# Feed forward and channel mixing written out block by block, with each block's norm placed between the next block's products

## The diff under test

Both stages are written out over the 8 blocks in place of the loops. In the feed forward the mean of block n-1 comes behind the first gate and up products of block n, and its variance behind the third; VectorE and ScalarE take their parts of that norm between the parts of block n. The first block's tokens are loaded ahead of the weights, TensorE waits for w2 only at the first down product, and the mixing's weights are loaded in this stage. In the mixing xk and xr have two buffers each and are made one block ahead; the mean of block n-1 comes behind the r product of block n, and its variance behind the v product. The diff, with the removed lines left out (the function before shows them):

```diff
@@ -77,10 +77,12 @@
             nc.all_engine_barrier()
         delta_rule(nc, io, ones)
         nc.all_engine_barrier()
...
+        with x_in_sbuf("x_last") as x, ExitStack() as last:
+            weights = [last.enter_context(nc.sbuf_tensor("mix_" + w, [P, KD, D], F32)) for w in ("wr", "wk", "wv")]
+            mu = last.enter_context(nc.sbuf_tensor("mu", [P, 2 * KD], F32))
+            delta_feed_forward(nc, io, x, list(zip(weights + [mu], ("mix_wr", "mix_wk", "mix_wv", "mu"))), ones)
             nc.all_engine_barrier()
...
+            channel_mix(nc, io, x, weights, mu, ones)
...
@@ -2002,7 +2004,7 @@
...
+def delta_feed_forward(nc, io, x, mix_weights, ones):
...
@@ -2013,37 +2015,39 @@
...
+        mid, x_old = sb("mid", [P, 2, KD, BLK]), sb("x_old", [P, 2, KD, BLK])
...
+        norm_w_in, up_in, down_in, mix_in, eps_ready, padded = (sem(n) for n in ("norm_w_in", "up_in", "down_in", "mix_in", "eps_ready", "padded"))
+        mid_in, x_in, sum_ready = ([sem(f"{n}{j}") for j in range(2)] for n in ("mid_in", "x_in", "sum_ready"))
...
         ctx.preset()
         with nc.Block() as block:
             @block.sync
             def _(sp):
...
+                def tokens_in(n):
+                    start = 2 * CH + n * BLK
+                    sp.dma_start(mid[:, n % 2], io["mid"][:, :, start + 2 * CH:start + 2 * CH + BLK]).then_inc(mid_in[n % 2], 16)
+                    sp.dma_start(x_old[:, n % 2], io["x2"][:, :, start:start + BLK]).then_inc(x_in[n % 2], 16)
+
+                sp.dma_start(norm_w[:], io["f_norm_w"]).then_inc(norm_w_in, 16)
+                tokens_in(0)
+                sp.dma_start(w1[:], io["f_w1"]).then_inc(up_in, 16)
+                sp.dma_start(w3[:], io["f_w3"]).then_inc(up_in, 16)
+                sp.dma_start(w2[:], io["f_w2"]).then_inc(down_in, 16)
+                tokens_in(1)
+                for dst, name in mix_weights:
+                    sp.dma_start(dst[:], io[name]).then_inc(mix_in, 16)
+                for n in range(2, BLOCKS):
+                    sp.wait_ge(sum_ready[n % 2], n // 2 + START)
+                    tokens_in(n)
+                sp.wait_ge(mix_in, 16 * len(mix_weights) + START)
 
             @block.gpsimd
             def _(pool):
@@ -2053,81 +2057,103 @@
 
             @block.tensor
             def _(pe):
...
                 rms.tensor_var(pe, 0, var_ps[:])
...
+                pe.wait_ge(up_in, 16 * 2 + START)
+                for n in range(BLOCKS):
+                    pe.wait_ge(y2_ready, KD * n + KD + START)
+                    for m in range(KF):
+                        c = KF * n + m
+                        if c >= 2:
+                            pe.wait_ge(hidden_ready, c - 1 + START)
+                        for w, dst, done in ((w1, gate_ps, gate_done), (w3, up_ps, up_done)):
+                            for k in range(KD):
+                                mm = nc.tensor.matmul(dst[m % 2][:], w[:, k, P * m:P * m + P], y2[:, k], start=(k == 0), stop=(k == KD - 1))
+                            mm.then_inc(done, 1)
+                        if n and m == 0:
+                            norm.tensor_mean(pe, z, z_ready, n, mean_ps[:])
+                        if n and m == 2:
+                            norm.tensor_var(pe, n - 1, var_ps[:])
+                    if n == 0:
+                        pe.wait_ge(down_in, 16 + START)
+                    for f in range(KF):
+                        pe.wait_ge(hidden_ready, KF * n + (f + 1) + START)
+                        if f == KF - 3 and n + 1 < BLOCKS:
+                            rms.tensor_var(pe, n + 1, var_ps[:])
+                        for m in range(KD):
+                            mm = nc.tensor.matmul(acc[m][:], w2[:, f, P * m:P * m + P], hidden[:, f], start=(f == 0), stop=(f == KF - 1))
+                    mm.then_inc(down_done, 1)
+                norm.tensor(pe, BLOCKS - 1, z, z_ready, BLOCKS, mean_ps[:], var_ps[:])
 
             @block.scalar
             def _(act):
                 act.wait_ge(eps_ready, 2 + START)
                 rms.scalar(act, 0, var_ps[:], mid[:, 0], mid_in[0], 16)
...
+                for n in range(BLOCKS):
+                    for m in range(KF):
+                        c = KF * n + m
+                        act.wait_ge(gate_done, c + 1 + START)
+                        if c >= 2:
+                            act.wait_ge(hidden_ready, c - 1 + START)
+                        nc.scalar.activation(silu[:, m % 2], gate_ps[m % 2][:], ACT.Silu).then_inc(silu_ready, 1)
+                        if n and m == 1:
+                            norm.scalar_square(act, n - 1)
+                        if n and m == 2:
+                            norm.scalar_std(act, n - 1, var_ps[:])
+                    if n + 1 < BLOCKS:
+                        rms.scalar(act, n + 1, var_ps[:], mid[:, (n + 1) % 2], mid_in[(n + 1) % 2], 16 * ((n + 1) // 2 + 1))
+                norm.scalar(act, BLOCKS - 1, var_ps[:])
 
             @block.vector
             def _(dve):
...
+                def prepare(n):
+                    dve.wait_ge(mid_in[n % 2], 16 * (n // 2 + 1) + START)
+                    rms.vector(dve, n, mid[:, n % 2], y2[:], mean_ps[:])
                     dve.wait_ge(rms.done, n + 1 + START)
                     for k in range(KD):
                         nc.vector.tensor_scalar(y2[:, k], y2[:, k], norm_w[:, k:k + 1], None, ALU.mult).then_inc(y2_ready, 1)
 
...
+                def hidden_sum(n):
+                    dve.wait_ge(down_done, n + 1 + START)
+                    dve.wait_ge(sum_ready[n % 2], n // 2 + 1 + START)
+                    for m in range(KD):
+                        last = nc.vector.tensor_tensor(z[:, m], acc[m][:], z[:, m], ALU.add)
+                    last.then_inc(z_ready, 1)
+
+                def centre(n):
+                    dve.wait_ge(z_ready, n + 1 + START)
+                    dve.wait_ge(norm.done, n + START)
+                    norm.vector_centre(dve, n, z, mean_ps[:])
+
+                def normed(n):
+                    start = (n // NBLK) * (PAD + T) + PAD + (n % NBLK) * BLK
+                    norm.vector_out(dve, n, norm.centre, x[:].rearrange("p k b t -> p k (b t)")[:, :, start:start + BLK])
+
+                prepare(0)
+                for n in range(BLOCKS):
+                    if n:
+                        hidden_sum(n - 1)
+                    for m in range(KF):
+                        c = KF * n + m
+                        dve.wait_ge(silu_ready, c + 1 + START)
+                        dve.wait_ge(up_done, c + 1 + START)
+                        nc.vector.tensor_tensor(hidden[:, m], up_ps[m % 2][:], silu[:, m % 2], ALU.mult).then_inc(hidden_ready, 1)
+                        if n and m == 0:
+                            centre(n - 1)
+                        if n and m == 2:
+                            normed(n - 1)
+                    dve.wait_ge(x_in[n % 2], 16 * (n // 2 + 1) + START)
+                    dve.wait_ge(norm.centre_ready, n + START)
+                    nc.vector.tensor_tensor(z[:], x_old[:, n % 2], mid[:, n % 2], ALU.add).then_inc(sum_ready[n % 2], 1)
+                    if n + 1 < BLOCKS:
+                        prepare(n + 1)
+                hidden_sum(BLOCKS - 1)
+                centre(BLOCKS - 1)
+                normed(BLOCKS - 1)
+
+
...
@@ -2136,123 +2162,132 @@
...
+        wr, wk, wv = weights
+        step = sb("mix_step", [P, KD, BLK])
+        xr2, xk2 = ([sb(f"{w}{j}", [P, KD, BLK]) for j in range(2)] for w in ("xr", "xk"))
...
         ctx.preset()
         with nc.Block() as block:
             @block.sync
             def _(sp):
...
+                for n in range(BLOCKS):
+                    sp.wait_ge(norm.done, n + 1 + START)
+                    sp.dma_start(io["out"][:, :, n // NBLK, (n % NBLK) * BLK:(n % NBLK + 1) * BLK], y[:, n % 2]).then_inc(stored[n % 2], 16)
                 for half in range(2):
...
+                    sp.wait_ge(stored[half], 16 * (BLOCKS // 2) + START)
 
             @block.gpsimd
             def _(pool):
                 nc.gpsimd.memset(norm.eps[:], 1e-5).then_inc(eps_ready, 1)
...
+                for n in range(BLOCKS):
+                    pool.wait_ge(relu_ready, n + 1 + START)
+                    nc.gpsimd.tensor_tensor(k_act[:], k_relu[:], k_relu[:], ALU.mult).then_inc(k_act_ready, 1)
 
             @block.tensor
             def _(pe):
...
+                def product(dst, w, src, done):
+                    for m in range(KD):
+                        for k in range(KD):
+                            mm = nc.tensor.matmul(dst[m][:], w[:, k, P * m:P * m + P], src[:, k], start=(k == 0), stop=(k == KD - 1))
+                    mm.then_inc(done, 1)
+
+                for n in range(BLOCKS):
+                    pe.wait_ge(xk_ready, KD * (n + 1) + START)
+                    pe.wait_ge(relu_ready, n + START)
+                    product(k_ps, wk, xk2[n % 2], k_done)
+                    pe.wait_ge(xr_ready, KD * (n + 1) + START)
```

(192 more changed lines are left out.)

11 lines of the change are left out of this document (1 added, 10 removed).

## The program it belongs to

```python
def rmsnorm(x, w):
    return x * jax.lax.rsqrt(jnp.mean(x * x, axis=-1, keepdims=True) + EPS) * w
...
            y = x + y @ out_w * gate
            y2 = rmsnorm(y, ff_norm_w)
            y = y + jax.nn.silu(y2 @ ff_w1) * (y2 @ ff_w3) @ ff_w2
...
            x_prev = jnp.concatenate([jnp.zeros((B, 1, C), x.dtype), x[:, :-1, :]], axis=1)
            xr = mu_r * x + (1.0 - mu_r) * x_prev
            xk = mu_k * x + (1.0 - mu_k) * x_prev
            r = jax.nn.sigmoid(jnp.einsum('btc,dc->btd', xr, W_r))
            k = jnp.einsum('btc,dc->btd', xk, W_k)
            k_act = jnp.square(jax.nn.relu(k))
            out = r * jnp.einsum('btc,dc->btd', k_act, W_v)
...
    x = _layernorm(x + _L1_attn_ref(...), axis=-1)
    x = _layernorm(x + _L1_ffn_ref(...), axis=-1)
```

## Where the time went without the edit

| | |
|---|---|
| time, median of 3 runs | 4791.67 us (4786.15 to 4791.99) |
| the profiled execution | 4790.4 us, span 4788.6 us |
| granted TensorE clock, mean over the span | 0.926 of full speed |
| busy over the span | PE 84%, DVE 49%, ACT 40%, POOL 30% |
| feed forward, 4083 to 4573 us of the span | 490 us, PE busy 409.99, DVE busy 158.36, granted clock 0.88 |
| mixing, 4573 to 4789 us of the span | 216 us, PE busy 133.59, DVE busy 103.43, granted clock 0.82 |

### Its profile

The page is one execution under the profiler, slowest core; times in us unless marked ns, Lnnn a source line. Parts: engine busy times, 40 slices in busy tenths (PEclk is TensorE's granted clock), DMA queues, the critical chain, the costliest instruction groups (busy, mean ns, idle before and its releaser), DMA issues. The chain is left out here.

```text
span 4788.6 us, 148745 instructions
## 1 busy us (share of the span) xinstructions
PE 4030.1 (84%) x66016; PEld 2688.9 (56%) x66017; DVE 2354.1 (49%) x3437; ACT 1907.8 (40%) x2815; POOL 1427.9 (30%) x1335
## 2 busy tenths in 40 slices
PE   8788798887698874999989998999989998788855
PEld 4333243332444543888878887888878887333322
DVE  4333343333311134666766666666766666233344
ACT  2222222222111112665666655665666665111122
POOL 0000000000210022665656565666656565000000
PEclk9998899888699997999999999999999999898988
DMA  3000000000401122000000000000000000100000
GB/s 117 3 0 0 0 16 3 0 0 0 188 15 32 36 68 85 7 11 10 10 9 9 10 10 11 7 10 10 11 8 10 10 11 9 54 18 26 5 16 26
DMA packets 76426, 105.53 MB, mean 22 GB/s; under 512 B 7424, under 2 KB 58432, under 8 KB 73536
## 3 DMA queue, kind: packets, MB, share of 16 engines
q1 hardware_dynamic: 65600, 74.07, 4.5%
q10 hardware_dynamic: 7168, 14.17, 0.8%
q0 software_dynamic: 3072, 8.39, 0.5%
HBM read 68.69 MB, written 27.92 MB: 20 GB/s over the span
## 5 line engine op out<-in xcount | busy, mean ns | idle before, releaser
L586 POOL MEMSET c_zeros<- 128x256 f32 x1 | 0.3, 313 | 1207.2 <-POOLq L51 1207.2
L1478 DVE TENSOR_TENSOR d_rhs_lv<-d_qk,d_ex 128x256 f32<-128x256 f32 x386 | 265.7, 740 | 0.0
L2068 PE MATMUL f_bank<-f_y,f_w 128*128 128x512 f32 x512 | 228.3, 607 | 6.7 <-DVE f_y L2104 6.4
L1705 PE MATMUL d_f<-d_rows,d_pick 64*128 64x128 f32 x1584 | 123.5, 297 | 76.8 <-DVE d_qk L1453 51.2
L1133 POOL TENSOR_TENSOR d_lhs_diag<-d_kb,d_ex 128x512 f32<-128x512 f32 x65 | 147.5, 2269 | 103.4 <-ACT d_exs L1270 98.7
L2068 PEld LDWEIGHTS f_bank<-f_y,f_w 128*128 128x128 f32 x512 | 100.6, 197 | 138.0 <-issue 127.8
L407 PE MATMUL l_bank<-y,w 128*128 128x512 f32 x256 | 129.7, 670 | 51.7 <-DVE y L449 51.7
L129 ACT ACTIVATE l_norm_square<-l_norm_centre 128x1024 f32<-128x1024 f32 x24 | 25.4, 1057 | 358.2 <-DVE l_norm_centre L142 358.2
L1507 DVE COPY_PREDICATED d_UQ<-d_level_masks,d_Z 128x256 f32<-128x256 uint32 x256 | 99.2, 437 | 138.8 <-issue 115.7
L1705 PEld LDWEIGHTS d_f<-d_rows,d_pick 64*128 64x128 f32 x1584 | 104.7, 199 | 92.2 <-issue 74.9
L1150 POOL TENSOR_TENSOR d_MMi<-d_MM,d_masks 128x512 f32<-128x512 f32 x64 | 81.8, 1277 | 239.1 <-ACT d_MM L1274 239.1
(11 more groups left out here) (359 smaller groups left out, 10671.7 us busy)
## 6 DMA issues: line engine op xcount, KB each, us to landing
sorted_in<-c_zeros SPq DMA_DIRECT2D x1, 5248.0 KB, 27.1
c_r_in<-sorted_in SPq DMA_DIRECT2D x40, 128.0 KB, 2.0
sorted_out<-c_r_y ACTq DMA_DIRECT2D x40, 128.0 KB, 1.7
c_gate<-in_expert_gate SPq DMA_DIRECT2D x9, 512.0 KB, 13.7
c_up<-in_expert_up SPq DMA_DIRECT2D x9, 512.0 KB, 14.5
c_down<-in_expert_down SPq DMA_DIRECT2D x9, 512.0 KB, 15.1
f_mid<-mid SPq DMA_DIRECT2D x9, 512.0 KB, 4.0
d_xb<-x SPq DMA_DIRECT2D x34, 128.0 KB, 2.8
```

Source lines behind the costliest of these rows:

```text
L1478: last = nc.vector.tensor_tensor(rhs_lv[:, l, :, j].rearrange("p h (m t) -> p h m t", t=half), blocks(qk2[p][:, c, :, j], half)[:, :, :, 1 ...
L1705: mm = nc.tensor.matmul(ps[:, P * hp:P * hp + P], pick[HALF[y], G4 * y + hp], rows[HALF[y], j], start=True, stop=True)
L2068: mm = nc.tensor.matmul(dst[m % 2][:], w[:, k, P * m:P * m + P], y2[:, k], start=(k == 0), stop=(k == KD - 1))
```

## Timing with the edit

The edit saved 3.4% of the run time.

The changed kernel takes 4629.05 us (median of 4, 4628.35 to 4636.23) against 4791.83 us: ratio 0.9664, 95% interval 0.9648 to 0.9681, or 162.8 us less. The profiled execution is the slowest of the four, 4636.23 us (span 4634.4): its stages ahead of the change ended 9.9 us later than in the trace of before.

| stretch | before, us | after, us | saved | forecast |
|---|---|---|---|---|
| end of the delta rule to the first gate product | 28.3 | 21.4 | 6.9 | 7 |
| first product of block 0 to first product of block 7 | 401.3 | 333.4 | 67.9 | 51 |
| last feed-forward block and change of stage, to the first k product | 71.0 | 62.7 | 8.3 | 4 |
| mixing, first k product to the k product of block 7 | 169.6 | 94.5 | 75.1 | 69 |
| from there to the end | 40.3 | 34.5 | 5.8 | 0 |

What follows compares the result with a forecast made beforehand. TensorE was taken to bound both stages, idle or at half speed where a block's norm hangs on VectorE and ScalarE. Savings of 51 + 7 + 69 + 4 = 131 us gave 4661 us, range 4640 to 4688.

Steps and rivals of the forecast that it cites:

- The mixing becomes bound by TensorE's 32 matmuls, 14 us a block, 69 us saved.: Mixing: with inputs made ahead, TensorE and VectorE overlap, a block falling from 23.9 to 14 us; 7 x 9.9 = 69 us.
- VectorE's work at 12.5 us a block: Mixing: VectorE's 103.4 us are about 12.5 us a block, just under the 13.7 us of TensorE's 32 matmuls.
- The feed forward saves 7.3 us a block, 51 us.: Feed forward, between blocks: 13.6 + 1.2 - 3.4 - 2.5 - 0.6 - 1.0 = 7.3 us, seven times, 51 us.
- 2.5 us of waiting for y2: Feed forward, before a block's first products: the next block waits only for y2, so 2.5 us of the gap stay.
- 1.0 us for a clock that falls in it: Feed forward, between blocks: about 1 us taken off the saving for a clock that drops in the shorter gap.
- 0.6 us a block for a wait of TensorE behind VectorE's reciprocal.: Feed forward: 0.6 us taken off each block's saving for a wait behind VectorE's reciprocal.
- Starts: 7 us at the feed forward, where tokens are loaded first, and 4 us at the mixing, whose weights are already there.: Stage starts: tokens first and w2 later give some 7 us; mixing weights already there save about 4 us.
- The way in which it might end slower, a written-out stream that is not fed fast enough, with TensorE at the low clock,: Feed forward: TensorE staying at 0.85 us a matmul adds some 360 us, about 5020 us in all; slower, chance 0.02.

## Review

### Why the prediction was right in direction and too small in size

The main cause of the 162.8 us is the order of work: TensorE no longer stands still, and no longer drops to its low clock, while VectorE and ScalarE finish a norm or make inputs. Over seven feed-forward blocks TensorE was idle for 43.7 us before and for 8.8 us after, at a granted clock of 0.90 and then 0.99; over seven blocks of the mixing it was idle for 58.7 us before and not at all after, at 0.84 and then 0.98. In the changed kernel, with the mixing's inputs made late again the time rose by 69.0 us, and with the feed forward's norm put back at its block's end by 40.5 us; with both stages' starts as before it lost 13.4 us. The old kernel only written out, in its old order, gained 29.5 us. The new order inside the old loops was not run.

- *The mixing becomes bound by TensorE's 32 matmuls, 14 us a block, 69 us saved.* Right: 13.73 us a block without a gap at a granted clock of 0.98, 75.1 us saved. It is making the inputs a block ahead that did it. That needs no second buffer: with one buffer each the time was 4628.7 us against 4629.05. VectorE makes the next inputs behind the mean, and the mean stands behind the k and r products that read the old ones. Some 3 of the 6 us more than forecast are 8 matmuls at 0.43 us: the old loop made mean and variance for a block ahead of the first, which does not exist. The forecast put VectorE's work at 12.5 us a block; its 103.4 us over 8 blocks are 12.9, one norm too many among them, and in the changed kernel it is busy for 12.6 of the 13.73 us, so the conclusion holds.
- *The feed forward saves 7.3 us a block, 51 us.* Mis-sized: it saved 67.9 us over seven blocks, 9.7 us each. The step that failed is what stays in front of the next block's first products: 2.5 us of waiting for y2, their input, and 1.0 us for a clock that falls in it. Measured were a gap of 1.26 us and behind it 8 products in 3.70 us, at the full clock. The forecast took the gap from the kernel before, where the square root's table load of 1.28 us lies behind the wait for the variance. It overlooked that writing the loop out would move this load to 10 us earlier, out of the chain that makes y2; in the old kernel only written out the load had moved too. With the load alone put back behind its wait in the changed kernel, the gap was 2.68 us, the 8 products took 5.40 us, and the kernel took 4650.4 us. That is inside the forecast's range of 4640 to 4688 us, and the same seven blocks took 353.4 us, 48 us less than before against the 51 forecast. So 21 us of the 32 that the forecast lacked are this one load, 3.1 us a block: 1.4 us for itself and 1.7 us for the clock that it costs.
- *0.6 us a block for a wait of TensorE behind VectorE's reciprocal.* It did not come: the 40 matmuls behind the variance run through in 17.33 us, 0.43 us each.
- *Starts: 7 us at the feed forward, where tokens are loaded first, and 4 us at the mixing, whose weights are already there.* Right: 6.9 us at the first, and at the second a wait of 7.4 us from the feed forward's last norm to the mixing's first step became 1.9 us. With both undone the kernel lost 13.4 us.
- *Not counted.* From the traces only, each undone by no run of its own: the old loop made the rms norm of a ninth block that does not exist, and its last residual sum stood behind it (TensorE waited 3.75 us for that sum, now 1.38 us); and the mixing's last block now begins at the full clock (k product 3.60 us against 5.22), which with what follows saves 5.8 us to the end.
- *The way in which it might end slower, a written-out stream that is not fed fast enough, with TensorE at the low clock,* did not come: the granted clock over seven feed-forward blocks is 0.99, and the written-out kernel in the old order was faster, not slower.

On the table load, the Trainium skill (ScalarE: Activation LUTs, What ACT_TABLE_LOAD costs) gives about 1283 ns for the load itself, and the traces agree (1.28 us each). It adds a drain of about 1380 ns for every switch; no trace here shows one: in the run with the load put back behind its wait the load runs from 4193.15 for 1.28 us, and the square root starts at 4194.44, 0.01 us behind its end.

### What to carry to other kernels

Put a block's norm between the next block's products, and make inputs behind a wait that the engine has anyway; look first at the order on the in-order engine, and only then at second buffers. When a loop is written out, look at where ScalarE's table loads come to lie: here one moved from behind a wait to 10 us ahead of the instruction that needs it, and so ran during the wait. A gap on TensorE is to be priced with the clock behind it: here 1.4 us more of gap cost 3.1 us a block.

### What the runs showed of the hardware that was not expected

- TensorE's granted clock went with gaps of one to four microseconds after dense work. It held at the full level behind the gaps of 1.26 us in front of all seven such blocks of the changed kernel (8 products in 3.70 us), and fell behind all seven gaps of 2.68 to 2.69 us with the table load late (5.40 us, granted clock 0.67). Behind 2.46 us, with the old order written out or with the norm back at its block's end, it did both (the mean's 4 matmuls took 1.98 us, or 3.3 to 3.7 us). Behind 3.75 us, in the kernel before, it fell in seven of eight blocks.
- In the mixing VectorE's last multiplication takes 1.73 us in six blocks of the changed kernel and 1.225 us before. In these six it starts while GpSimd's square of k still runs (GpSimd 4536.01 to 4537.90, VectorE 4537.25 to 4538.98). The changed kernel's last two blocks have no such overlap, nor has any block with the mixing's inputs made late, and there it takes 1.22 to 1.23 us. So the longer time comes with the overlap; what the two engines contend for was not tried, and VectorE had 1.1 us to spare, so it cost nothing here. The Trainium skill (SBUF — State Buffer, Terms) says that the two engines share a pair of ports, held by one of them for a whole instruction; the 0.5 us more for an overlap of 0.65 us are a little less than a wait for the whole overlap would be, and no run here shows the ports themselves.
